# Expert blocks in scaled float16 parts, owner read one block ahead, shorter gate for the second batch

**Profiler page.** One profiled execution on the slowest core, in us unless ns is written; L12 is line 12 of the kernel. 1 busy time (PEld: TensorE's weight loads), 2 busy tenths in 40 slices (PEclk: granted clock), 3 DMA queues, 4 the chain that ended last, 5 costly groups with the idle time before them and its releaser, 6 DMA issues. The chain is left out here.

```text
span 845.1 us, 22270 instructions
## 1 busy us (share of the span) xinstructions
PE 766.6 (91%) x9183; PEld 525.9 (62%) x9183; DVE 532.6 (63%) x834; ACT 704.3 (83%) x941; POOL 650.9 (77%) x416
## 2 busy tenths in 40 slices
PE   2899999999999999999999999999999878749991
PEld 0346565656565656666666666666656568639991
DVE  6856666666667666666776667666665886413453
ACT  3899998999999998999899989899899966326673
POOL 5789887878888888889899879999999823554441
PEclk9999999999999999999999999999999997859996
DMA  5602047303030303031212132231300033121213
GB/s 177 153 2 62 19 108 119 77 5 76 5 79 3 79 2 79 2 80 25 57 39 76 40 76 55 61 76 40 77 11 12 30 88 75 39 69 50 80 38 94
DMA packets 41394, 49.30 MB, mean 58 GB/s; under 512 B 6577, under 2 KB 25399, under 8 KB 41168
## 3 DMA queue, kind: packets, MB, share of 16 engines
q1 hardware_dynamic: 38128, 43.31, 21.7%
q0 software_dynamic: 2496, 4.24, 1.6%
q10 hardware_dynamic: 672, 0.33, 0.2%
HBM read 14.28 MB, written 9.25 MB: 28 GB/s over the span
## 5 line engine op out<-in xcount | busy, mean ns | idle before, releaser
L909 POOL TENSOR_TENSOR pl<-p,ph 128x1024 f16<-128x1024 f32 x242 | 511.6, 2131 | 71.8 <-ACT ph L805 71.7
L972 DVE TENSOR_REDUCE mx<-mps 128x1 f32<-128x1024 f32 x249 | 304.1, 1221 | 132.0 <-PE mps L637 129.9
L804 ACT ACTIVATE p<-sps,escale 128x1024 f32<-128x1024 f32 x256 | 287.5, 1123 | 43.0 <-PE sps L617 36.5
L805 ACT ACTIVATE ph<-sps,escale 128x1024 f16<-128x1024 f32 x256 | 286.3, 1118 | 0.0
L715 PE MATMUL pair_bank<-v,ph 128*128 128x65 f16 x2048 | 214.7, 193 | 5.0 <-DVE ao L1012 4.3
L715 PEld LDWEIGHTS pair_bank<-v,ph 128*128 128x128 f16 x2048 | 190.8, 97 | 39.8 <-DVE pl L976 4.1
L717 PE MATMUL pair_bank<-v,ph 128*128 128x64 f16 x2048 | 214.5, 195 | 0.0
L719 PE MATMUL pair_bank<-v,pl 128*128 128x65 f16 x2048 | 214.1, 192 | 0.0
L717 PEld LDWEIGHTS pair_bank<-v,ph 128*128 128x128 f16 x2048 | 190.1, 97 | 29.1 <-issue 0.3
L616 PE MATMUL sps<-q_hh,k_hl 128*128 128x512 f16 x512 | 194.7, 380 | 3.2 <-ACT ph L805 2.8
L617 PE MATMUL sps<-q_lm,k_h 65*128 65x512 f16 x512 | 195.4, 382 | 0.0
(11 more groups left out here) (249 smaller groups left out, 958.3 us busy)
## 6 DMA issues: line engine op xcount, KB each, us to landing
q_hh<-work SPq DMA_DIRECT2D x60, 128.0 KB, 2.3
k_hl<-work SPq DMA_DIRECT2D x58, 128.0 KB, 2.5
q_lm<-work SPq DMA_DIRECT2D x30, 128.0 KB, 2.4
k_h<-work SPq DMA_DIRECT2D x30, 128.0 KB, 2.6
sorted<-pad SPq DMA_DIRECT2D x1, 2990.0 KB, 17.6
xb<-sorted SPq DMA_DIRECT2D x46, 65.0 KB, 1.9
v<-in_w1T SPq DMA_DIRECT2D x8, 352.0 KB, 3.5
v<-home SPq DMA_DIRECT2D x4, 512.0 KB, 4.0
```

The source lines that it names most:

```text
L804: nc.scalar.activation(p32[:, n % 4, :], sps[:, n % 2, :], ACT.Exp, bias=EXP_BIAS, scale=escale[:, 0:1])
L805: nc.scalar.activation(ph[:, n % 4, :], sps[:, n % 2, :], ACT.Exp, bias=EXP_BIAS, scale=escale[:, 0:1]).then_inc(s_exp, 1)
L909: nc.gpsimd.tensor_tensor(pl[:, n % 4, :], p32[:, n % 4, :], ph[:, n % 4, :], ALU.subtract).then_inc(s_subp, 1)
L972: nc.vector.tensor_reduce(mx[:, i // TB, i % TB:i % TB + 1], src, AX.X, ALU.max).then_inc(s_mx, 1)
```

**Timings so far.**

- time, median of 3 runs: 844.38 us (842.92 to 845.8)
- the profiled execution: 847.13 us, its span 845.1 us
- PE busy: 766.6 us, 91%
- ACT busy: 704.3 us, 83%
- POOL busy: 650.9 us, 77%
- DVE busy: 532.6 us, 63%
- granted clock of PE: 0.969 of full speed
- second attention product, 3 x 2048 float16 passes: 193 to 195 ns each
- down product in float32, 276 PE instructions: 40.6 us busy

**Reference program.**

```python
def _L0_attn_ref(x, Wq, Wk, Wv, Wo, bo):
    ...
    dot = jnp.einsum('bihd,bkhd->bhik', q, k)
    w = jax.nn.softmax(dot / jnp.sqrt(jnp.float32(HEAD_DIM)), axis=-1)
    a = jnp.einsum('bhij,bjhd->bihd', w, v)
    a = a.reshape(b, s, N_HEADS * HEAD_DIM)
    return a @ Wo + bo

def _L0_ffn_ref(hidden_states, wqkv, w1, w2):
    ...
    mixed = hidden_states @ wqkv.T
    q, k, v = jnp.split(mixed, 3, axis=-1)
    attn = jax.nn.softmax(q[..., :, None] * k[..., None, :], axis=-1)
    logits = jnp.einsum('bsej,bsj->bse', attn, v).reshape(-1, E)
    top_logits, idx = jax.lax.top_k(logits, TOP_K)
    scores = jax.nn.softmax(top_logits, axis=-1)
    ...
    for e in range(E):
        h1 = x_rep @ w1[e].T
        a, g = jnp.split(h1, 2, axis=-1)
        he = jax.nn.silu(a) * g @ w2[e].T
        out = out + jnp.where((expert_ids == e)[:, None], he, jnp.zeros((), out.dtype))
    out = out * scores.reshape(-1, 1)
    ...
x = _layernorm(x + _L0_attn_ref(x, L0_attn_Wq, L0_attn_Wk, L0_attn_Wv, L0_attn_Wo, L0_attn_bo), axis=-1)
x = _layernorm(x + _L0_ffn_ref(x, L0_ffn_wqkv, L0_ffn_w1, L0_ffn_w2), axis=-1)
```

**Change tried.** The block's tokens and both expert weights are split in float16 high and low parts instead of fp32r (hidden product) and float32 (down product). The rows are scaled by 2048 when they are copied out; the weights are scaled by units found from the largest absolute value of w1 and of w2. To find these, DVE takes twelve maxima over raw copies of w1 and w2 in pairs 0, 1 and 4 of the attention, and two small PE jobs and seven small DVE steps make the units in pairs 8 to 10. w2 is loaded in pair 13, its high part is made by ACT and its low part by DVE at the start of the expert stage (three instructions of up to 118 x 1024 each). The hidden width is cut in chunks of 117, 117 and 118. The down product has nine float16 passes; its left side, the turned hidden values, is copied by ACT in one instruction (high) and by DVE in one more (low). PE reads the owner of block i + 1 in iteration i, after the hidden product. ACT takes the turned hidden values before the tokens of block i + 2. The second batch's gate loses a number of small DVE steps, is done in iterations 2 to 8, and its sends start one block earlier in POOL's order.

```diff
--- before.py
+++ after.py
@@ -25,6 +25,10 @@
 V_TOP = 32768.0
 QK_TOP = 4096.0
 XW_TOP = 16384.0
+X_UNIT = 2048.0
+W_TOP = 32768.0
+HE_UNIT = 2.0 ** -40
+BACK_UNIT = 2.0 ** 29
 MAX_UNIT = 32768.0
 QK_UNIT = QK_TOP / (D * XW_TOP * XW_TOP)
...
@@ -43,7 +47,10 @@
         10: ("maxima", 0), 11: ("turn", 0), 12: ("add", 0), 13: ("turn", 1), 14: ("add", 1), 15: ("values", 1)}
 
 
-FRONT_JOBS = {(9, 15): ("turnx", 0), (10, 9): ("turnx", 1), (10, 15): ("mix", 0), (11, 0): ("mix", 1), (13, 0): ("rank", 0)}
+WEIGHT_UNITS = {(9, 6): 0, (9, 10): 1, (9, 11): 2, (9, 14): 3, (10, 2): 4, (10, 6): 5, (10, 11): 6}
+WEIGHT_TOPS = {(0, 13): 0, (0, 14): 1, (1, 1): 2, (1, 2): 3, (1, 6): 4, (1, 10): 5, (1, 11): 6, (1, 14): 7,
+               (4, 2): 8, (4, 6): 9, (4, 10): 10, (4, 14): 11}
+FRONT_JOBS = {(8, 15): ("wtop", 0), (9, 0): ("wspread", 0), (9, 15): ("turnx", 0), (10, 9): ("turnx", 1), (10, 15): ("mix", 0), (11, 0): ("mix", 1), (13, 0): ("rank", 0)}
 FRONT_WORK = (("vector", 9, 0, "statistics", 0), ("vector", 9, 0, "statistics", 1), ("vector", 9, 1, "statistics", 2),
               ("vector", 9, 2, "spread", 0), ("vector", 9, 2, "spread", 1),
...
@@ -66,14 +73,13 @@
 HIGH_W1_AT = {(14, 1): 0, (14, 2): 1, (14, 4): 2, (14, 6): 3, (14, 8): 4, (14, 9): 5, (14, 11): 6, (14, 14): 7}
 LOW_W1_AT = {(15, 2): 0, (15, 6): 1, (15, 10): 2, (15, 14): 3, (15, 15): 4}
 LATE_WORK = {2: (("sums", 0), ("invert", 0), ("values", 0)), 3: (("sums", 1), ("ratio", 0), ("best", 0), ("margin", 0)),
-             4: (("match", 0), ("first", 0), ("match", 1), ("second", 0)),
-             5: (("match", 2), ("first", 1), ("match", 3), ("count", 0)),
-             6: (("share", 0), ("total", 0), ("share", 1), ("weight", 0)),
-             7: (("over", 0), ("tally", 0), ("summed", 0), ("tally", 1), ("place", 0)),
-             8: (("where", 0), ("where", 1), ("passed", 0)), 9: (("owner", 0), ("owner", 1))}
+             4: (("match", 0), ("first", 0), ("match", 1), ("second", 0), ("match", 2)),
+             5: (("first", 1), ("match", 3), ("count", 0)),
+             6: (("share", 0), ("total", 0), ("share", 1), ("weight", 0), ("over", 0), ("tally", 0), ("summed", 0)),
+             7: (("tally", 1), ("place", 0), ("where", 0), ("where", 1)), 8: (("passed", 0), ("owner", 0), ("owner", 1))}
 LATE_RANK = 4
 LATE_LOGITS = 4
-LATE_SEND = 6
+LATE_SEND = 5
 FRONT_SCALAR = {(11, 10): "products", (12, 5): "logits"}
 PIECES = ((0, 3), (3, 6), (6, 8))
...
@@ -81,7 +87,8 @@
 ROW = D + 2
 WORK = 6 * H * HD + 2 * T * P + 4 * S
 NOWHERE = 1 << 20
-F_CHUNKS = [(0, 128), (128, 128), (256, 96)]
+F_CHUNKS = [(0, 117), (117, 117), (234, 118)]
+FC = 118
 
 
...
@@ -139,8 +147,20 @@
         first_values = v
         end = 4 * E * F
         self.w1 = first_values[:, 0:end].bitcast(F32).rearrange("p (e f) -> p e f", e=E)
-        self.w1_lo = first_values[:, 0:end].bitcast(F32R).rearrange("p (e f) -> p e f", e=E)
-        self.w1_hi = work[:, 0:end].bitcast(F32R).rearrange("p (e f) -> p e f", e=E)
+        half = 2 * E * F
+        self.w1_hi = work[:, 0:half].rearrange("p (e f) -> p e f", e=E)
+        self.w1_lo = work[:, half:2 * half].rearrange("p (e f) -> p e f", e=E)
+        self.w2_hi = work[:, 2 * half:2 * half + 3 * E * D].rearrange("p (e c d) -> p e c d", e=E, c=3)
+        self.w2 = sb("w2", [P, E, 3, D], F32)
+        raw = v[:, T * H * VW - 2 * E * 2 * F:].bitcast(F32)
+        self.w1_raw = raw.rearrange("p (n f) -> p n f", n=8)
+        self.w2_raw = raw[:, E * 2 * F - E * F:].rearrange("p (n f) -> p n f", n=4)
+        ws = sb("ws", [P, 32], F32)
+        self.tops, self.top = ws[:, 0:12], ws[:, 12:14]
+        self.bound, self.scale = ws[:, 14:16], ws[:, 16:18]
+        self.he_unit, self.silu_unit, self.back_unit = ws[:, 18:19], ws[:, 19:20], ws[:, 20:21]
+        self.half_back = ws[:, 24:25]
+        self.highest, self.spread_top = ws[0:2, 21:22], ws[0:2, 22:24]
         self.x1T = first_values[:, end:end + 2 * S].bitcast(F32)
         end += 2 * S
...
@@ -363,12 +385,17 @@
     if kind == "match":
         engine.wait_ge(f.s_const, FRONT_CONSTANTS)
         logits, top, first = (g[:, 3], one[:, 0], one[:, 1]) if k < 2 else (g[:, 7], one[:, 2], one[:, 3])
-        if k in (0, 2):
+        if k == 0 and b == 1:
+            last = unit.scalar_tensor_tensor(out=g[:, 6], in0=g[:, 4], scalar=0.0, in1=ranks, op0=ALU.is_equal, op1=ALU.mult)
+        elif k in (0, 2):
             then(compared(g[:, 6], logits, each(top), ALU.is_equal))
             last = unit.tensor_tensor(g[:, 6], g[:, 6], ranks, ALU.mult)
         else:
             last = compared(hot[:, k // 2], ranks, each(first), ALU.is_equal)
-        if k == 1:
+        if k == 1 and b == 1:
+            then(last)
+            last = unit.scalar_tensor_tensor(out=g[:, 7], in0=hot[:, 0], scalar=-3e38, in1=g[:, 3], op0=ALU.mult, op1=ALU.add)
+        elif k == 1:
             then(last)
             then(unit.tensor_scalar(g[:, 7], hot[:, 0], -3e38, None, ALU.mult))
...
@@ -387,19 +414,22 @@
             src = dst
     if kind == "share" and k == 0:
         engine.wait_ge(f.s_gexp, 2 * b + 2)
-        if b == 1:
-            then(unit.tensor_scalar(g[:, 5], g[:, 4], -1.0, 1.0, ALU.mult, ALU.add))
-            then(unit.reciprocal(g[:, 5], g[:, 5]))
-            then(unit.tensor_scalar(g[:, 4], g[:, 4], 1.0, None, ALU.add))
-            then(unit.tensor_tensor(g[:, 4], g[:, 4], g[:, 5], ALU.mult))
-        last = unit.tensor_tensor(g[:, 6], g[:, 4], f.chosen[:, PAD:, :], ALU.mult)
-    if kind == "total":
+        last = unit.tensor_tensor(g[:, 6], g[:, 5 if b else 4], f.chosen[:, PAD:, :], ALU.mult)
+    if kind == "total" and b == 1:
+        last = unit.tensor_reduce(one[:, 4], g[:, 6], AX.X, ALU.add)
+    elif kind == "total":
         then(unit.tensor_reduce(one[:, 4], g[:, 6], AX.X, ALU.add))
-        last = unit.reciprocal(one[:, 3], one[:, 4])
-    if kind == "share" and k == 1:
+        then(unit.reciprocal(one[:, 3], one[:, 4]))
+        last = unit.tensor_scalar(one[:, 3], one[:, 3], f.back_unit, None, ALU.mult)
+    if kind == "share" and k == 1 and b == 1:
+        then(unit.tensor_scalar(one[:, 3], one[:, 4], f.back_unit, -0.5, ALU.mult, ALU.mult))
+        last = unit.tensor_scalar(f.rows[b][:, 0, :, D + 1], one[:, 3], f.half_back, None, ALU.add)
+    elif kind == "share" and k == 1:
         then(unit.tensor_tensor(g[:, 7], g[:, 6], each(one[:, 3]), ALU.mult))
         last = unit.tensor_tensor(f.picked[:], hot[:], both(g[:, 7]), ALU.mult)
-    if kind == "weight":
+    if kind == "weight" and b == 1:
+        last = unit.tensor_scalar(f.rows[b][:, 1, :, D + 1], one[:, 3], -1.0, f.half_back, ALU.mult, ALU.add)
+    elif kind == "weight":
         last = unit.tensor_reduce(f.rows[b][:, :, :, D + 1], f.picked[:], AX.X, ALU.add)
     if kind == "over":
         totals = f.ranked[:, TB * E:TB * E + E]
@@ -410,9 +440,13 @@
     if kind == "summed":
         last = unit.tensor_tensor(f.summed[:], f.below[:], f.tally[:, 0].unsqueeze(1).broadcast_to([P, E, E]), ALU.mult)
     if kind == "place":
-        then(unit.tensor_scalar(f.tally[:, 2], f.tally[:, 1], float(P), None, ALU.mult))
-        then(unit.tensor_tensor(f.place[:], f.tally[:, 2].unsqueeze(1).broadcast_to([P, TB, E]),
-                                f.ranked[:, 0:TB * E].rearrange("p (t e) -> p t e", e=E), ALU.add))
+        ranked = f.ranked[:, 0:TB * E].rearrange("p (t e) -> p t e", e=E)
+        if b == 1:
+            then(unit.scalar_tensor_tensor(out=f.place[:], in0=f.tally[:, 1].unsqueeze(1).broadcast_to([P, TB, E]),
+                                           scalar=float(P), in1=ranked, op0=ALU.mult, op1=ALU.add))
+        else:
+            then(unit.tensor_scalar(f.tally[:, 2], f.tally[:, 1], float(P), None, ALU.mult))
+            then(unit.tensor_tensor(f.place[:], f.tally[:, 2].unsqueeze(1).broadcast_to([P, TB, E]), ranked, ALU.add))
         last = unit.tensor_tensor(f.picked[:], hot[:], both(f.place[:]), ALU.mult)
     if kind == "where" and k == 0:
...
@@ -465,7 +499,7 @@
     f.wait_part(act, b, "subtract" if kind == "products" else "margin", 0)
     part = f.prod if kind == "products" else f.g[:, 4]
     if b == 1 and kind == "logits":
-        nc.scalar.activation(part, part, ACT.Tanh, scale=0.5).then_inc(f.s_gexp, 1)
+        nc.scalar.activation(f.g[:, 5], part, ACT.Tanh, scale=0.5).then_inc(f.s_gexp, 1)
     else:
         nc.scalar.activation(part, part, ACT.Exp).then_inc(f.s_gexp, 1)
...
@@ -573,6 +607,9 @@
             for pp in range(PAIRS):
                 par = pp % 2
                 wo_row = pp % HALF * P
+                if pp == 0:
+                    sp.dma_start(f.w1_raw, io["w1T"].rearrange("e h f -> (e h f)").rearrange(
+                        "(p n f) -> p n f", p=P, n=8)).then_inc(f.s_w1raw, 16)
                 if pp:
                     sp.wait_ge(s_misc, first_job(pp))
                     sp.wait_ge(s_wo, 16 * pp)
@@ -583,6 +620,14 @@
```

(184 more changed lines are left out.)

**Forecast.** The prediction took PE to set the pace of freely running expert blocks; block, gate and owner-read gains less norm, w2-split and maxima costs summed to about 3 us off, giving 841.5 us, range 831 to 850.

**Effect.** Run time went up by 3.1%.

The changed kernel takes 871.6 us (868.79 to 872.64, 8 runs) beside 844.78 us of the kernel before (842.92 to 847.73, 8 runs): 3.1% slower, ratio 1.0311, 95% interval 1.0293 to 1.0329.

A forecast was written before the change was run, and what follows sets the result against it.

The forecast's parts named there:

- A free block takes 1.95 us: Expert stage: a freely running block takes about 1.95 us, where one took 2.07; 27 such blocks give 3.2 us.
- nine float16 down passes at 0.50 us: Expert stage, down product on PE: nine passes at an estimated 0.05 to 0.06 us each, 0.50 us instead of 0.67.
- The loop over DVE allows 2.0 us: Hidden product's end to next token turn: silu 0.46, product 0.52, new subtraction 0.55, token subtraction 0.28, with latencies 2.0 us.
- Reading the owner ahead gives 0.05 us per block: Expert stage, PE: reading the owner ahead gives about 0.05 us more, beside the shorter down product.
- The blocks with the first batch's norm cost 2.5 us more: Eleven expert blocks with the first batch's last norm: DVE holds 1.45 us plus 0.7 to 1.2 late work, costing 2.5 us.
- Gate and owner reads give 3 us: The gate's fewer steps and the owner reads give 3 us net of the new DVE subtraction, an estimate.
- Splitting w2 costs 0.5 us, the maxima 0.3: Splitting w2 at the expert stage's start costs 0.5 us; twelve absolute maxima on DVE in the attention another 0.3.
- The stretch over the second batch's sends stays: From 728 to 756 us, over sixteen sends, PE is busy 10.29 of 28 us; kept as is, possibly several us either way.
- The strongest way to the other side: DVE's extra 0.55 us per block binds in gate and norm blocks, weight maxima delay attention's row maxima: 849 us; slower 0.30.

**Why the prediction was wrong.**

The forecast was about 3 us off, 841.5 us; the change added 26.8 us. The main cause is that the expert blocks became bound by the instructions that PE's sequencer carries out itself. The down product went from three address registers per block to six, and with the owner read (0.64 us), the waits and the hidden product's four this makes 2.40 us of sequencer work in a row, while PE's own passes would need less than 2 us. The step between blocks grew from 2.10 to 2.46 us, 10.9 us over the last 30 steps. With the down product's address fixed the step fell to 2.26 us, and with the old order of ACT's and DVE's work put back as well to 1.98 us. The second cause, 7.1 us, is a standstill at the end of the attention: while POOL's sends start 1.27 us apart, the semaphore updates of PE's matmuls come 1.6 to 2.9 us late, and ACT waits for them. It went away when a small POOL operation was put between the sends there. The forecast had no term for either.

- **A free block takes 1.95 us.** Wrong, 2.46 us. The forecast sized the nine float16 down passes at 0.50 us from their columns and loads. That is right for the array: 0.51 us with a fixed address, and the whole block took 1.98 us once the sequencer and the new order were out of the way. But two of every three passes need an address of their own from the owner register, 0.12 us of the sequencer each. Right behind the owner read this stretched the nine passes to 0.76 us; with the read put back in its old place they ran as closely as with fixed addresses and the block still took 2.53 us, so it is the sum that binds. The sum had PE's passes and the loop over DVE, and no term for the sequencer. The records of the kernel before had the term: seven address instructions, four waits and a read, near 2.0 us of a 2.07 us block, so that three more could hardly be free. The Trainium skill, "Advanced Engine Details and Errata", section "Sequencer and Instruction Queues", says that the sequencer puts engine instructions in a queue and carries out control instructions itself, while others can be read and queued. The trace agrees that queued passes run on meanwhile: three hidden passes started at 790.05, 790.20 and 790.35 us, during the read (790.00 to 790.64 us). That more are read and queued during it is not shown: the next pass came at 790.75 us.
- **The loop over DVE allows 2.0 us.** The 1.95 us of the sum is neither this nor the 1.85 us that the savings on PE alone give, but a value between them. The kind of limit was right, the path wrong. The forecast went from the hidden product over silu and the gated product. The loop that closes first goes from the turn of tokens over the turned hidden values, ACT's high part (0.58 us), DVE's low part (0.62 us) and the tokens' low part (0.28 us) to the next turn, because the change puts hidden values ahead of tokens on both engines. It takes 2.25 us (turn at 815.98 to turn at 818.23 us with the fixed address), and was the limit only once the register instructions were gone: the old order alone in the complete kernel left the step at 2.46 us.
- **Reading the owner ahead gives 0.05 us per block.** Right: 0.07 us in the changed kernel (taken back, the kernel took 877.21 us) and 0.03 us in the kernel before, where the time did not move (ratio 0.9992).
- **The blocks with the first batch's norm cost 2.5 us more.** They cost nothing: 2.46 us from block 30 on, 2.47 before it. DVE's own load was sized at 1.45 us a block, while the three instructions that the forecast names add up to 1.35 us. DVE's late work fits in time that the slower pace leaves it.
- **Gate and owner reads give 3 us.** From the first silu to that of block 9 the changed kernel took 30.0 us and the kernel before 28.1, so 1.9 us were lost. The early owner read alone, in the kernel before, brought this stretch to 25.5 us, but the stretch over the sends gave most of it back. The gate's shorter chain was not measured by itself.
- **Splitting w2 costs 0.5 us, the maxima 0.3.** From the last exponential to the first silu both kernels take 16.0 us, so the split cost nothing that shows. Up to the last pair the attention lost 1.8 us: 0.8 before pair 1, 0.5 in pair 9 and 0.5 in pair 14. Pairs 1 and 4, which hold ten of the twelve maxima, lost nothing. Which edits cost the 1.8 us was not tried.
- **The stretch over the second batch's sends stays.** It stayed, with 1.4 us more up to block 15. What the forecast left open was why it is there, and so it did not see that the sends of the first batch could do the same. Before, each of them in the last pair started under a DVE subtraction of about 1.2 us, ended 0.83 us or more after it, took 1.7 to 1.9 us and came 2.0 us or more behind the last one. In the changed kernel ACT had slipped 0.4 us against POOL by the last pair (ACT's work came 1.8 us later than before, POOL's sends 1.3 to 1.4). From the third send there on (1.24 us, 1.82 before) most sends missed the subtractions or met only their ends; these took 0.96 us and came 1.27 us apart; ACT then stood idle for 0.71, 2.97 and 2.25 us and the stage lost 7.1 us. PE, which waited in turn, was granted 1.2 GHz from 666.4 to 673.2 and from 680.1 to 683.5 us, where the kernel before had 2.4 GHz throughout. With a POOL operation of mostly 0.7 us between them they came 2.0 us or more apart and 7.1 and 7.0 us were back, in two kernels: one with the second batch's sends spaced as well (869.9 us), one with the old order of tokens and hidden values in place of that (865.14 us). There most sends started under no subtraction and took 1.0 us, so it is their spacing and not their length that counts. That the slip is what let them run closer is read from the trace and was not tried by itself. For the long send the Trainium skill, "SBUF — State Buffer", section "Who interferes with whom", has a rule: a DVE instruction with two SBUF inputs and a GpSimd instruction that reads SBUF exclude each other, and the later one waits. The 1.7 us under the subtraction, against 0.96 us beside none, agree with it, as far as a send is such a reading instruction, which no run here shows.

The strongest way to the other side that the forecast named was sized at 849 us and rested on DVE in the gate and norm blocks and on the weight maxima; none of these is where the time went.

**What to carry to other kernels.**

Where addresses come from a register, count the sequencer's instructions per round as a term of its own: here 0.12 us for each new address or wait and 0.64 us for a value read from memory, against 0.057 us for a float16 pass of 128 columns. Splitting the weights in high and low parts doubles the addresses that come from the register, here from three to six. When a new step is put in a loop between engines, follow each engine's order around to the same instruction of the next round, since the loop that closes first can be one that the order alone has made.

**What the runs showed of the hardware that was not expected.**

Where POOL issues indirect DMAs 1.27 us apart, the semaphore updates that PE's matmuls give come late, by up to 21.7 us, and the engines that wait for them stand still. With sends 2.0 us apart in the attention, the updates of the score matmuls come at most 0.08 us after the matmul's end, and with sends 2.5 us apart in the expert stage all of PE's come 0.01 to 0.02 us after it. Updates that DVE and ACT give are not late even in the bad stretch: from 736 to 764 us of the changed kernel each that is recorded comes 0.01 to 0.02 us after its instruction (DVE 745.50 and 745.51 us, ACT 744.81 and 744.82), while PE's came in order and late (738.76 and 741.19, 740.16 and 752.50, 741.27 and 763.01 us).

In the changed kernel this is 7 us of the attention and most of the 22 us between the silus of blocks 10 and 11; in the kernel before it is the 17.6 us between blocks 11 and 12 (a matmul ended at 732.81, its update came at 749.65 us). It moved along with the close spacing: with the second batch's sends spaced, it came over the scatters that then ran 1.28 us apart (matmul 776.55, update 783.27 us). By what way POOL's DMAs hold these updates up is not shown.
